# First projection token-major and unrolled, with the preparation inside it; output projection, statistics and gate logits of the first attention in one stage

## What was changed

`prepare`, `first_operands` and the old `project_first` go. The new `project_first` is unrolled over the eight blocks, with each engine's steps in one fixed order and counted semaphores. All q and k are made with tokens on the partitions, 512 columns at a time, and rotated by VectorE alone with tables of 8 frequencies per token; TensorE then transposes the softmax attention's q and k and the linear attention's q. The norms and bounds of `prepare` lie in block 0, the quantized matrix in block 1, and the row statistics are made in three groups ahead of blocks 1 and 2. The inputs are loaded in the order in which they are wanted. GpSimd has no work in the blocks; the constants are made by it at the start of the same stage. The weight matrix of v has 8 more columns, from which come the logits' part of xn. After the attention, `project_and_gate` takes the place of three stages: the inverse sums are repeated over the rows by a matmul with a 0/1 matrix (made by GpSimd during the attention) in place of the trip through DRAM, the product with Wproj has 8 more columns that hold Wproj times the gated Wgate, mean and deviation are applied to the logits at the end, and the normalised rows are written to DRAM by ScalarE's activations as they come. The routing stage waits for four semaphores in place of two.

```diff
-def first_operands(nc, c, x, W, x_all):
...
-def project_first(nc, C, F, xn_all, qf_all, kv_sum, scale_qk, qk_out, v_out):
...
-def prepare(nc, C, W, score, w_ffn, w_kept, w_saved, load_next):
...
+    def take(self, pe, name):
+        n = self.index[name]
+        if n >= self.ring:
+            for marks, step in self.jobs[n - self.ring][1:]:
+                marks.wait(pe, step)
+        return self.tiles[n % self.ring]
...
+def project_first(nc, C, W, x, x_all, qf_all, kv_sum, gate_w, logits, score, w_ffn, w_kept, w_saved, qk_out, v_out):
...
+        rot, banks = Slots2(c, "rot", rot_jobs, 1), Slots2(c, "bank", jobs, 3)
...
+            load_x(0, 0, 1)
+            sp.dma_start(wl[:, :, :], W["W_qkv"].rearrange("(c p) n -> p c n", p=P)[:, :, 0:2 * D]).then_inc(wl_ld, 16)
...
+            load_x(1, 1, 4)
...
+            xn_rows(0)
...
+            for b in range(NB):
...
+                dve_s.wait(act, f"lin add {b}")
+                if b:
+                    dve_s.wait(act, f"feat {b - 1}")
+                    pe_s.wait(act, f"sum {b - 1}")
...
+                for name, cols, scale in sides:
+                    step(f"relu {name} {b}", act.activation(pos[:, :, cols], rl[:, :, cols], ACT.Relu, scale=scale))
...
+                for name, cols, scale in sides:
+                    step(f"exp {name} {b}", act.activation(feat[:, :, cols], rl[:, :, cols], ACT.Exp, scale=scale))
...
+                pe_s.wait(act, f"fv {b}")
...
+                    pe_s.wait(act, f"T{name} f {b}")
+                    step(f"hi {name} {b}", act.activation(part16[:, 0, 2 * side:2 * side + 2, :],
+                                                          banks.tile(f"T{name} f {b}")[:, :, :], ACT.Copy,
+                                                          scale=score[0][:, side:side + 1]))
...
+                if b + 1 < NB:
+                    xn_rows(b + 1)
+                pe_s.wait(act, f"Tq {b}")
+                step(f"qf {b}", act.activation(qf_all[:, :, b * QB:(b + 1) * QB], banks.tile(f"Tq {b}")[:, :, :], ACT.Copy))
+                if b + 1 < NB:
+                    h_rows(b + 1)
...
+            def rope(b, s, job, tab, out):
+                spin = lambda a, lead: a.rearrange(lead + " (g s d) -> " + lead + " g s d", s=2, d=8)
+                for m, half in enumerate("AB"):
+                    tiles = slice(4 * (b % NQB) + 2 * m, 4 * (b % NQB) + 2 * m + 2)
+                    rows = slice(2 * m, 2 * m + 2)
+                    pe_s.wait(dve, f"{job}{half} {b}")
+                    src = banks.tile(f"{job}{half} {b}")[:, :, :]
+                    wide = lambda k, n: tab[:, k, tiles, :].unsqueeze(2).to_broadcast([P, 2, n, 8])
+                    flat = lambda a: a.rearrange("p t (g d) -> p t g d", d=8)
+                    step(f"{s} cos{half} {b}", tt(flat(out[:, rows, :]), flat(src), wide(0, 64), ALU.mult))
+                    if half == "A" and (s, b) != ("lin", 0):
+                        dve_s.wait(dve, f"lin add {b}" if s == "soft" else f"soft add {b - 1}")
+                    step(f"{s} low{half} {b}", tt(spin(turned[:, rows, :], "p t")[:, :, :, 0, :],
+                                                  spin(src, "p t")[:, :, :, 1, :], wide(1, 32), ALU.mult))
+                    step(f"{s} high{half} {b}", tt(spin(turned[:, rows, :], "p t")[:, :, :, 1, :],
+                                                   spin(src, "p t")[:, :, :, 0, :], wide(2, 32), ALU.mult))
+                dve_s.wait(dve, f"{s} highB {b}")
+                step(f"{s} add {b}", tt(out[:, :, :], out[:, :, :], turned[:, :, :], ALU.add))
...
+            for b in range(NB):
+                if b and b + 1 < NB:
+                    normalise(b + 1)
...
+                rope(b, "lin", "qk", table[0], rl)
+                if b == 0:
+                    tops()
+                    root(1)
+                    normalise(1)
+                    bounds()
...
+                rope(b, "soft", "fqk", table[1], rf)
+                if b == 0:
+                    scores()
...
+                act_s.wait(dve, f"exp k {b}")
+                step(f"feat {b}", stt(out=feat[:, :, :], in0=feat[:, :, :], scalar=1.0, in1=pos[:, :, :],
+                                      op0=ALU.min, op1=ALU.add))
...
+                for side, name in enumerate("qk"):
+                    act_s.wait(dve, f"hi {name} {b}")
+                    step(f"lo {name} {b}", stt(out=part16[:, 1, 2 * side:2 * side + 2, :],
+                                               in0=banks.tile(f"T{name} f {b}")[:, :, :],
+                                               scalar=score[0][:, side:side + 1],
+                                               in1=part16[:, 0, 2 * side:2 * side + 2, :], op0=ALU.mult,
+                                               op1=ALU.subtract))
+                pe_s.wait(dve, f"sum {b}")
...
+            def token_rows(name, b, half, src, weights, width):
+                d = banks.take(pe, f"{name}{half} {b}")
+                for t in range(2):
+                    at = ("AB".index(half) * 2 + t) * P
+                    for n in range(NF):
+                        mm = pe.matmul(d[:, t, 0:width], src[:, n, at:at + P], weights(n),
+                                       start=n == 0, stop=n == NF - 1)
+                step(f"{name}{half} {b}", mm)
+            def turn(ring, name, src):
+                d = ring.take(pe, name)
+                for f in range(NF):
+                    for t in range(4):
+                        mm = pe.transpose(d[:, f, t * P:(t + 1) * P], src(t, f), ident[:, :])
+                step(name, mm)
...
+            for b in range(NB):
+                act_s.wait(pe, f"xnT {b}")
+                for half in "AB":
+                    token_rows("qk", b, half, xnT, lambda n: wl[:, n, :], 2 * D)
+                if b == NPRE:
+                    act_s.wait(pe, "square 0")
...
+                act_s.wait(pe, f"hT {b}")
...
+                for half in "AB":
+                    token_rows("fqk", b, half, hT, lambda n: flat(n, 0, 2), 2 * D)
...
+                for half in "AB":
+                    token_rows("v", b, half, xnT, lambda n: wv[:, n, :], D + E)
+                d = banks.take(pe, f"fv {b}")
+                for t in range(4):
+                    for n in range(NF):
+                        mm = pe.matmul(d[:, t // 2, (t % 2) * D:(t % 2 + 1) * D], hT[:, n, t * P:(t + 1) * P],
+                                       flat(n, 2, 3), start=n == 0, stop=n == NF - 1)
+                step(f"fv {b}", mm)
...
+                dve_s.wait(pe, f"soft add {b}")
+                for side, name in enumerate("qk"):
+                    turn(banks, f"T{name} f {b}", lambda t, f: rf[:, t, side * D + f * P:side * D + (f + 1) * P])
+                if b + 1 < NB:
+                    turn_x(b + 1)
+                dve_s.wait(pe, f"feat {b}")
+                turn(banks, f"Tq {b}", lambda t, f: feat[:, t, f * P:(f + 1) * P])
+                if b + 1 < NB:
+                    turn_z(b + 1)
+                d = banks.take(pe, f"sum {b}")
+                act_s.wait(pe, f"vB {b}")
...
-def after_attention(nc, W, att, sums, inverse, x_all, stats):
...
-def row_statistics(nc, tag, stats, mean, rstd):
...
-def gate_logits(nc, C, W, x_all, mean, rstd, z_rows, z_kept, logits):
...
+def project_and_gate(nc, C, W, gate_w, wide, wide_ready, att, x_all, logits, z, z_rows, z_kept):
...
+            for j in range(1, NB):
+                load_values(sp, j)
...
+            for j in range(NB):
+                pool.wait_ge(a_ld[j], 8 * 16)
+                pool.wait_ge(rep_kept, NF * (j + 1))
+                pool.tensor_tensor(a[j][:, :, :], a[j][:, :, :], r[j % 2][:, :, :], ALU.mult).then_inc(divided, 1)
...
+            def spread(j):
+                if j >= 2:
+                    act.wait_ge(divided, j - 1)
+                for f in range(NF):
+                    act.wait_ge(rep_ready, NF * j + f + 1)
+                    act.activation(r[j % 2][:, f, :], rep_ps[f][:, :], ACT.Copy).then_inc(rep_kept, 1)
...
+                for t in range(8 * m, 8 * m + 8):
+                    j = t // 4
+                    if j >= 4 and t % 4 == 0:
+                        act.wait_ge(z_kept[j % 4], 16 * (j // 4))
+                    act.activation(z[j % 4][:, t % 4, :], x_all[:, t, :], ACT.Identity,
+                                   bias=shift[:, t:t + 1], scale=rstd[:, t:t + 1]).then_inc(z_ready, 1)
...
+            def tile(t):
+                dve.wait_ge(x_ready, t + 1)
+                place = x_ps[t % XS]
+                tt(x_all[:, t, :], x_all[:, t, :], place[:, 0:D], ALU.add).then_inc(x_added, 1)
+                tt(logits[:, t, :], logits[:, t, :], place[:, D:WID], ALU.add).then_inc(x_free, 1)
...
+            for j in range(NB):
+                for t in range(4 * j, 4 * j + 4):
+                    tile(t)
+                    if t % 4:
+                        statistics(t - 1)
+                statistics(4 * j + 3)
```

(190 more changed lines are left out.)

1103 lines of the change are left out of this document (436 added, 667 removed).

## The computation

```python
xn = layernorm(x)                                    # no gain, no bias
q, k, v = heads(xn @ W_qkv)                          # linear attention, rope base 500000
q, k = rope(q), rope(k)
q_feat, k_feat = elu(q * 0.25) + 1, elu(k) + 1
kv, k_sum = einsum('bhtd,bhtv->bhdv', k_feat, v), k_feat.sum(2)
...
h = layernorm(xn, ln1_g, ln1_b)                      # softmax attention, rope base 10000
q, k, v = heads(h @ Wqkv);  q, k = rope(q), rope(k)
attn = softmax(causal(q k^T / 4)) v
x1 = xn + attn @ Wproj
h2 = layernorm(x1, ln2_g, ln2_b)
gates = softmax(h2 @ Wgate)                          # 8 experts, top 2
...
w = quantize_int4(kernel) + a @ b                    # a weight of the second layer
```

## Where the time went without the edit

| stretch of the trace | us | what runs |
|---|---|---|
| 0 to 62 | 62 | constants, loads, `prepare` |
| 62 to 395 | 333 | `project_first`, eight blocks |
| 395 to 1230.6 | 836 | `narrow_attention` |
| 1230.6 to 1300 | 69 | `after_attention` |
| 1300 to 1356 | 56 | `row_statistics`, `gate_logits` |
| 1356 to 3336 | 1980 | routing, experts, second layer |

### One profiled run, no edit

The page is one execution under the profiler, slowest core; times in us unless marked ns, Lnnn a source line. Parts: engine busy times, 40 slices in busy tenths (PEclk is TensorE's granted clock), DMA queues, the critical chain, the costliest instruction groups (busy, mean ns, idle before and its releaser), DMA issues. The chain is left out here.

```text
span 3336.3 us, 49882 instructions
## 1 busy us (share of the span) xinstructions
PE 2951.5 (88%) x17989; PEld 1368.4 (41%) x17989; DVE 2118.2 (63%) x4785; ACT 1563.9 (47%) x2625; POOL 1047.4 (31%) x521
## 2 busy tenths in 40 slices
PE   4777699999999967789999958879999999999997
PEld 2444333333333326666666624432333333333326
DVE  4778689999989934700000045658878778779823
ACT  1343246677767751223222134424565665655570
POOL 1222200000000002022111032115777777777780
PEclk8888778999999987799999979978999999999998
DMA  4111221112212026323121045442202202202004
GB/s 151 51 50 50 64 58 39 25 32 43 45 46 43 11 53 109 111 68 91 57 86 50 22 142 171 139 131 53 58 8 62 60 8 64 58 8 64 4 11 164
DMA packets 162555, 213.58 MB, mean 64 GB/s; under 512 B 28352, under 2 KB 123280, under 8 KB 159920
## 3 DMA queue, kind: packets, MB, share of 16 engines
q1 hardware_dynamic: 145344, 176.23, 19.3%
q0 software_dynamic: 8704, 25.18, 2.8%
q10 hardware_dynamic: 8304, 9.51, 1.4%
HBM read 130.12 MB, written 80.22 MB: 63 GB/s over the span
## 5 line engine op out<-in xcount | busy, mean ns | idle before, releaser
L872 POOL TENSOR_TENSOR at_probs<-at_probs 128x2048 f32<-128x2048 f32 (+3 forms) x208 | 732.8, 3528 | 222.4 <-ACT at_probs L910 136.9
L910 ACT ACTIVATE at_probs<-at_st 128x512 f32<-128x512 f32 (+3 forms) x1280 | 588.4, 541 | 445.8 <-PE at_st L996 284.4
L381 DVE TENSOR_REDUCE at_part<-at_s 128x1 f32<-128x512 f32 (+3 forms) x1280 | 689.9, 604 | 77.2 <-PE at_s L419 34.9
L363 ACT ACTIVATE at_probs<-at_st 128x1024 f32<-128x1024 f32 (+3 forms) x640 | 541.8, 894 | 284.1 <-PE at_st L438 143.9
L936 DVE TENSOR_REDUCE at_part<-at_s 128x1 f32<-128x512 f32 x768 | 498.8, 684 | 68.9 <-PE at_s L988 64.9
L988 PE MATMUL at_s<-at_kT,at_qT 96*128 96x512 f16 (+3 forms) x1280 | 391.4, 361 | 28.9 <-DMA at_kT<-klo 10.0
L996 PE MATMUL at_st<-at_qT,at_kT 98*128 98x512 f16 (+3 forms) x1280 | 379.9, 356 | 15.1 <-ACT at_probs L910 10.5
L419 PE MATMUL at_s<-at_kT,at_qT 48*128 48x512 f16 (+3 forms) x1280 | 363.3, 370 | 28.3 <-DMA at_kT<-klo 13.2
L505 PE MATMUL at_acc<-at_probs,at_v 128*32 128x512 f32 (+3 forms) x2560 | 309.3, 557 | 8.9 <-ACT at_otile L350 8.8
L930 DVE CUSTOM_DVE_ANT_0 at_s<-at_s,at_later 128x384 f32<-128x384 f32 (+3 forms) x512 | 247.0, 498 | 110.2 <-PE at_s L988 109.7
L2467 DVE TENSOR_TENSOR ex_ot<-ex_bank,lin_b 128x512 f32<-128x512 f32 x32 | 22.1, 692 | 449.5 <-PE ex_bank L2497 449.5
(11 more groups left out here) (304 smaller groups left out, 3557.7 us busy)
## 6 DMA issues: line engine op xcount, KB each, us to landing
att<-at_otile SPq DMA_DIRECT2D x64, 256.0 KB, 2.1
lin_w<-in_W SPq DMA_DIRECT2D x16, 1024.0 KB, 8.4
at_v<-v SPq DMA_DIRECT2D x14, 1024.0 KB, 14.5
v<-pr_vt SPq DMA_DIRECT2D x32, 256.0 KB, 2.9
exp_out<-ex_ot POOLq DMA_DIRECT2D x32, 256.0 KB, 2.6
v<-p_vt SPq DMA_DIRECT2D x32, 256.0 KB, 4.5
fi_a<-att SPq DMA_DIRECT2D x8, 1024.0 KB, 6.0
at_qT<-qhi SPq DMA_DIRECT2D x14, 512.0 KB, 8.8
```

The costliest lines, as they stand in the source:

```text
L363: act.activation(probs[:, quad % RING, heads_down * p:heads_down * (p + 1), off:QB], st_ps[n % st_slots][:, :, off:QB], ACT.Exp, scale=EXP ...
L381: dve.tensor_reduce(part[:, w % 2, qt * HG + h, j:j + 1], s_ps[n % S_SLOTS][:, 0:width], AX.X, ALU.max).then_inc(item_free, 1)
L872: pool.tensor_tensor(total, total, probs[:, slots.slot[quad], :, off:QB], ALU.add).then_inc(add_done, 1)
L910: act.activation(probs[:, slots.slot[quad], h, off:QB], st_ps[n % ST_SLOTS][:, off:QB], ACT.Exp, scale=EXP_SCALE).then_inc(exp_done, 1)
```

## Timing with the edit

The edit saved 5.3% of the run time.

The kernel takes 3160.02 us (median of 4 runs, 3154.76 to 3164.63) against 3338.16 us before; ratio 0.9471, 95% interval 0.9441 to 0.9501. It is faster by 178 us.

A forecast was written before the change was run, and what follows sets the result against it. The prediction took TensorE to bound the first stage's blocks at 32 to 33 us each. From 3336 us it took 85 for the first stage and 43 behind the attention, giving 3208 us, range 3168 to 3248.

The forecast's parts named there:

- VectorE's time: In a first-stage block: 18,400 elements a partition at 684 ns for 512, at most 24.6 us, mostly beside TensorE.
- TensorE's unit costs: First-stage blocks: 0.90 us per 512-column matmul, 0.15 per transpose, 0.49 per product for the sums; 31.5 us a block.
- one of slack: First-stage blocks: 31.5 us of TensorE work was forecast to become 32 to 33 us a block.
- The start: First stage: block 0 begins near 30 us and carries norms and bounds, some 20 us more; stage ends at about 310 us.
- Behind the attention: Stretch after the first attention: small products, their transposes and the inverses' DRAM trip go; 82 us instead of 125, 43 saved.
- the repetition: Behind the attention: new matmuls repeating the inverse sums, about 14 us, beside 35.3 us of products that stay.
- The way it could have ended slower: First-stage blocks: TensorE and VectorE take turns, 56 us each; kernel near 3396 us; slower by over 0.5% given 0.03.

## Afterwards

### Why the gain was larger than forecast

**The main cause of the gain.** The kernel went from 3338.2 to 3160.0 us, where I had forecast 3208. In the profiled executions, which differ by 183 us, 128 us of the gain lie in the first stage, which ended at 397.8 us and now ends at 269.8; 94 of these come from its blocks and 34 from an earlier start of the first block. The blocks got shorter because TensorE waits far less in them: from the third on a block takes 27.8 us where it took 41.3 on average, TensorE's idle time in it is 0.7 us in place of some 9, and its granted clock 1.00 in place of 0.88 to 0.93. That TensorE now sets the block was shown from both sides: 2.6 us more work for TensorE made the block 30.4 us, 2.3 us more for VectorE late in its order left it at 27.8.

**The largest part of it that a run isolated is GpSimd's leaving the blocks.** The kernel before had ten products of 128x512 on GpSimd in every block, and the VectorE operations that ran beside them were held up: in each block four operations on four elements a partition took 1.04 to 1.20 us in place of 0.16, and four that normalise xn 1.36 us in place of 0.41, 7.8 us together. With these products alone left out, the kernel before took 3277.9 us, 62 us less, its first stage ended at 346.7 us and its block took 35.3 us: that is 6.0 of the 13.5 us by which the block fell. By the trace no engine waited for a result of these products in the blocks from 103 to 274 us, so it was not their results that held the block. Put into the kernel after, on a tile without use, ten such products took the block from 27.8 to 31.6 us and the kernel from 3160.0 to 3179.3 us. It was not in my prediction as a cause at all; I took VectorE's time from a row that it does not touch (684 ns out of PSUM). The Trainium skill says of this, in "SBUF — State Buffer", section "Who interferes with whom", that VectorE and GpSimd share one pair of SBUF ports, that a VectorE instruction with two inputs in SBUF, or one like tensor_scalar in its two-port mode, and a GpSimd instruction that reads SBUF exclude each other for a whole instruction, and that one with at most one SBUF input outside those modes is not touched. The traces agree: beside GpSimd products of 1.23 us the small tensor_tensor operations of two SBUF tiles and the small tensor_scalar took 1.04 to 1.20 us; a reciprocal of one tile that began with such a product kept 0.17 us, and a product out of PSUM beside the products put in kept its 1.2 us.

**The other 7.5 us of the block.** Counted at the costs that the kernel after shows at full clock, from start to start (0.86 us for 512 columns, 0.43 for half, 0.11 for a transpose, 0.23 for a product of the sums), the block of before holds 26 x 0.86 + 8 x 0.43 + 16 x 0.11 + 8 x 0.23 = 29.4 us of TensorE work and that of after 16 x 0.86 + 16 x 0.43 + 40 x 0.11 + 8 x 0.23 = 26.9: only 2.5 us less, since half of what the six rotation matmuls cost (5.2 us) comes back as 24 transposes (2.6 us). The rest, some 5 us, is waits and clock: with GpSimd's products left out, TensorE still waited 29.1 us in seven blocks, 4.2 us each, against 0.7 after, and its granted clock was 0.90 to 1.00. This share is read from the traces; how much of it is due to the unrolled order, the three PSUM slots or the token-major layout was not separated.

**The step that failed: TensorE's unit costs.** The prediction took them from the kernel before, multiplied them by the new block's instructions to 31.5 us of TensorE work, and added one of slack; the block took 27.8. The path was right, TensorE does bound the block, and the slack was 0.9 us; the work was put 4.6 us too high. The products of the sums were put at 0.49 us each and took 0.23 us from start to start (2.1 us a block), the transposes at 0.15 and took 0.11 (1.5 us), the 512-column products at 0.90 and took 0.86 (0.6 us), those of half that at 0.45 and took 0.43 (0.4 us). Two things are in these 4.6 us. Read as the prediction read its rows, busy time divided by the number, the kernel after gives 0.25, 0.13, 0.88 and 0.46 us, or 28.5 us: so about 3.0 us a block come from costs taken at a low clock, and about 1.6 from that reading, since groups overlap in time (these add up to 28.5 us in a block in which TensorE is busy for 27.1). The cost of the products of the sums came from a stretch right behind TensorE's longest wait, 6.7 us a block on average and up to 7.6 for VectorE, where the granted clock was near one half. A window of those products in the kernel before:

```profile
182.70:186.20 3.50, 3.50 (x18) 3.50 (x18) 3.39 (x5) 0.00 (x1) 0.00 (x0) 0.54 0.00 0
```

Such a cost holds behind such a wait, and the change took the wait away. One added wait of 4.9 us in each block of the kernel after showed the same thing: the block grew by 7.1 us, the granted clock fell to between 0.90 and 0.95, and the products behind the wait took 0.61 us a record in place of 0.44, while those of the sums, late in the block, kept their 0.23 us. The fall of the clock behind a wait agrees with the Trainium skill, "TensorE: Matmul & The Clock Gate", section "What's actually happening", by which the clock has a throttled and a full level and recent activity sets it. Eight blocks of 32.5 against 27.8 us are 37.6 of the 43 us by which the first stage was missed. The remaining 5.4 are two small steps: its end before was 397.8 and not 395, and what the stage takes beyond eight such blocks was 269.8 - 8 x 27.8 = 47.4 us, not 50.

**The start.** The prediction had the first block begin near 30 us and carry 20 us for the norms, 50 us beyond eight equal blocks; measured were 47.4. The size was near, the split was not: the first block's products began at 25.5 us, and it took 34.7 us, only 6.9 above the 27.8. The second took 37.5 us, 9.7 above; there TensorE waited 5.8 us for VectorE, which had worked out the row statistics of 16 tiles first (5.3 us of it in bn_stats). The rest lies behind the last block's sums. That the first block begins 33 us earlier than before (58.3) is read from the traces alone; no run tested it.

**Behind the attention.** I had forecast 82 us in place of 125; it was 71.5 in place of 122.3. With the old three stages put back behind the new first stage the stretch took 121.9 us and the kernel 3198.6 us, so the gain of some 50 us there does not hang on the first stage. Of the 10.5 us by which 82 was too high, 4.6 lie in TensorE's work, and there the root is the same. I had put TensorE's work at 35.3 us for the projection's products and 14 for the repetition, 49.3 together, and it took 44.7 us. The 35.3 us hold three of eight groups of 16 records that took 6.7, 5.4 and 5.4 us behind waits for divided values, at a granted clock of 0.53, 0.68 and 0.69; the other five took 3.6 to 3.7 us at 1.00. In the new stage each of the eight takes 3.6 to 3.7 us, 29.4 us in all, for 8 columns more, while the repetition, put at 14, took 17.0. The other 5.9 us are the loads at the start and the statistics at the end, which took 26.8 us where the forecast left 32.7; the prediction had no cost of its own for them, and why they were shorter stays open.

**The 7 us of the attention are not shown to be the change's.** Its instructions are the same but for three operations of GpSimd at its start. It took 832.8 us before and 825.8 after, but 826.9 us in the kernel before without GpSimd's products, and 833.2 us in the kernel after with the old stages behind it.

**The way it could have ended slower**, TensorE and VectorE in turns at 56 us a block, did not come near: in a block TensorE was busy for 27.1 and VectorE for 21.8 of 27.8 us, so they overlapped for at least 21.1.

### What to carry to other kernels

Take TensorE's unit costs from rows at the full granted clock, from start to start, or look up the granted clock of the very window that a row comes from, before they stand in a sum for a stage whose waits will be gone. A wait of TensorE can count twice, once as time and once as clock: here an added one of 4.9 us cost 7.1. Before moving elementwise work to GpSimd, look at the VectorE instructions that run beside it: those with two SBUF inputs and the tensor_scalar operations took about as long as the GpSimd product here, even the tiny ones. And to see what bounds a block, add a few us to one engine at a time, and mind the place: 2.3 us late in VectorE's order cost the block nothing, 5.9 us at its start cost 3.8.

### What the hardware showed beyond that

A VectorE operation on four elements a partition took up to 1.20 us beside a GpSimd product of 128x512, and 0.16 us without it: for a chain of small operations, such as this inverse root, the loss was sevenfold. GpSimd's own product took 1.23 us beside these small operations and 1.27 us where VectorE was idle. In the last block of the kernel before, beside VectorE's 512- and 1024-element operations on SBUF, it took 6.31 / 4 = 1.58 us, and three of VectorE's took 1.65 to 1.75 us in place of 0.68 to 0.69: there both engines lost, VectorE about 1.0 us an operation and GpSimd 0.3.
